# Starting the stores of the edge counts from ScalarE's queue instead of SyncE's

## The edit

For each count, the two stores are issued by ScalarE, directly after that count's evacuation, with a wait of ScalarE for its own evacuation; they leave SyncE's program. What waits for the stores is unchanged. The loads of earlier counts (L438 to L441) are for repeated passes and stay with SyncE.

```diff
@@ SyncE's body of a period
                             for j in range(LASTC if last else BC):
                                 s = j % 2
-                                rows = bass.ds((b * BC + j) * P, P)
                                 if k is not None:
+                                    rows = bass.ds((b * BC + j) * P, P)
                                     sp.wait_ge(counted, at(k, NC_, b * BC + j - 1))
                                     sp.sem_inc(sp_step, 1)
                                     sp.dma_start(before[s], count32[rows, :]).then_inc(before_in[s], 16)
-                                sp.wait_ge(staged, at(k, NC_, b * BC + j + 1))
-                                sp.sem_inc(sp_step, 1)
-                                sp.dma_start(count32[rows, :], stage32[s]).then_inc(stored[s], 16)
-                                sp.dma_start(count16[rows, :], stage16[s]).then_inc(stored[s], 16)
                                 if j == 1 and not first:
                                     store_turned(b - 1, 1 - i)
@@ ScalarE
+                        def store_counts(b, j):
+                            s = j % 2
+                            rows = bass.ds((b * BC + j) * P, P)
+                            act.wait_ge(staged, at(k, NC_, b * BC + j + 1))
+                            act.sem_inc(act_step, 1)
+                            act.dma_start(count32[rows, :], stage32[s]).then_inc(stored[s], 16)
+                            act.dma_start(count16[rows, :], stage16[s]).then_inc(stored[s], 16)
+
@@ ScalarE's body of a period
                             evacuate(b, 0)
+                            store_counts(b, 0)
                             if not first:
                                 take_turned(b - 1, 1 - i, prev_hb, BC - 1)
                             evacuate(b, 1)
+                            store_counts(b, 1)
                             take_turned(b, i, hb, 0)
                             widen(b, i, hb, 1)
                             evacuate(b, 2)
+                            store_counts(b, 2)
                             take_turned(b, i, hb, 1)
                             if not first:
                                 exponents(b - 1, 1 - i)
                             evacuate(b, 3)
+                            store_counts(b, 3)
...
                             for j in range(4, BC):
                                 evacuate(b, j)
+                                store_counts(b, j)
                                 take_turned(b, i, hb, j - 1)
```

More of the change, by code:

```diff
@@ L311, in phase_edges @@
                      "spread_out", "picked", "top_out", "spread_made", "expanded", "logit_made", "exped", "multed", "messaged", "merged",
-                     "key_step", "shift_step", "logit_step", "merge_step", "pool_step", "sp_step", "other_step", "gather_reset", "wins_step", "passes_ready")
+                     "key_step", "shift_step", "logit_step", "merge_step", "pool_step", "sp_step", "other_step", "gather_reset", "act_step", "wins_step", "passes_ready")
             (hot, counted, staged, turned_ps, turned_out, dmask_made, outside_made, scored, maxed, emask_ps, emask_out,
              spread_out, picked, top_out, spread_made, expanded, logit_made, exped, multed, messaged, merged,
-             key_step, shift_step, logit_step, merge_step, pool_step, sp_step, other_step, gather_reset, wins_step, passes_ready) = (sem("l_" + n) for n in names)
+             key_step, shift_step, logit_step, merge_step, pool_step, sp_step, other_step, gather_reset, act_step, wins_step, passes_ready) = (sem("l_" + n) for n in names)
             rec_in = [sem(f"l_rec_in{i}") for i in range(2)]
```

## What the kernel has to compute

```python
h = jnp.maximum(_layernorm(x, axis=-1), 0.0)
# attention layer, 4 heads of 32
h = (x @ W).reshape(n, H, C)
e = leaky_relu(alpha_src[src] + alpha_dst[dst], 0.2)
ee = jnp.exp(e - segment_max(e, dst)[dst])
alpha = ee / (segment_sum(ee, dst)[dst] + SM_EPS)
out = segment_sum(h[src] * alpha[:, :, None], dst)
...
# the later layers, each with sums of this form
out = segment_sum(msgs, dst)          # msgs = rows of h at src, scaled
```

## The kernel as it stood

| | before |
|---|---|
| median of three runs | 1991.84 us |
| lowest, highest | 1987.28, 1992.39 us |
| the profiled execution, its own time | 1986.52 us |
| its span | 1984.8 us |
| TensorE busy (matmuls) | 1375.2 us, 69% |
| VectorE busy | 1060.4 us, 53% |
| GpSimd busy | 897.7 us, 45% |
| ScalarE busy | 710.3 us, 36% |
| stores of counts, 196 each of 196.0 KB and 98.0 KB | begun at 107.4 to 1284.3 us |

### One profiled run, no edit

One profiled execution on the slowest core, in us unless ns is written; L12 is line 12 of the kernel. 1 busy time (PEld: TensorE's weight loads), 2 busy tenths in 40 slices (PEclk: granted clock), 3 DMA queues, 4 the chain that ended last, 5 costly groups with the idle time before them and its releaser, 6 DMA issues. The chain is left out here.

```text
span 1984.8 us, 29886 instructions
## 1 busy us (share of the span) xinstructions
PE 1375.2 (69%) x8773; PEld 912.9 (46%) x8773; DVE 1060.4 (53%) x3264; ACT 710.3 (36%) x1449; POOL 897.7 (45%) x917
## 2 busy tenths in 40 slices
PE   2056677766667666666777777626999499499896
PEld 2035555555555555555555555513433344344443
DVE  6356666667666666666767677565004510620402
ACT  4044444444444444444444444406742300300000
POOL 2277777777777777777777777210000000000000
PEclk9578888888888888888888888867988799799898
DMA  5245555445444555554544445303520154154452
GB/s 137 64 103 126 124 124 124 123 123 126 124 123 125 130 130 134 130 130 124 124 122 123 122 124 127 87 2 130 196 72 0 65 174 158 65 179 154 162 197 70
DMA packets 238104, 237.09 MB, mean 119 GB/s; under 512 B 147528, under 2 KB 206789, under 8 KB 237901
## 3 DMA queue, kind: packets, MB, share of 16 engines
q1 hardware_dynamic: 209699, 176.60, 29.6%
q0 software_dynamic: 28352, 59.86, 14.0%
HBM read 152.49 MB, written 83.85 MB: 119 GB/s over the span
## 5 line engine op out<-in xcount | busy, mean ns | idle before, releaser
L509 POOL DMA_INDIRECT arena<-table,arena x882 | 860.1, 975 | 338.5 <-issue 263.4
L581 PE MATMUL psum<-ident,arena 128*128 128x128 f32 x882 | 262.8, 389 | 331.1 <-ACT arena L701 331.1
L1068 PE MATMUL psum<-arena 128*128 128x512 bf16 (+2 forms) x2100 | 407.3, 355 | 13.7 <-issue 13.1
L581 PEld LDWEIGHTS psum<-ident,arena 128*128 128x128 f32 x882 | 177.4, 201 | 382.3 <-ACT arena L701 284.3
L884 DVE TENSOR_SCALAR arena<-arena 128x392 bf16<-128x392 int16 x980 | 326.3, 333 | 0.0
L685 ACT ACTIVATE arena<-psum 128x392 f32<-128x392 f32 x196 | 98.4, 502 | 631.4 <-PE psum L562 518.9
L1068 PEld LDWEIGHTS psum<-arena 128*128 (+2 forms) x2100 | 186.2, 98 | 228.1 <-issue 21.1
L889 DVE TENSOR_REDUCE arena<-psum 128x1 f32<-128x1152 f32 x98 | 132.8, 1356 | 244.2 <-PE psum L582 241.0
L883 DVE TENSOR_SCALAR arena<-arena 128x128 bf16<-128x128 int16 x980 | 248.4, 253 | 4.3 <-PE psum L562 3.9
L582 PE MATMUL psum<-arena 128*128 128x128 bf16 x882 | 248.0, 291 | 0.0
L562 PE MATMUL psum<-arena 128*128 128x392 bf16 x980 | 232.4, 376 | 0.0
(11 more groups left out here) (258 smaller groups left out, 1306.8 us busy)
## 6 DMA issues: line engine op xcount, KB each, us to landing
count<-arena SPq DMA_DIRECT2D x196, 196.0 KB
arena<-turned SPq DMA_DIRECT2D x48, 784.0 KB, 4.3
arena<-count SPq DMA_DIRECT2D x48, 784.0 KB, 4.3
count<-arena SPq DMA_DIRECT2D x196, 98.0 KB
turned<-arena SPq DMA_DIRECT2D x24, 784.0 KB
arena<-table,arena POOLq DMA_INDIRECT x882
arena<-dst_rec SPq DMA_DIRECT2D x98, 72.0 KB
arena<-cnt_rec SPq DMA_DIRECT2D x196, 5.0 KB
```

Of the source, the lines that this page charges most:

```text
L509: gp.indirect_dma_start(slot[i][:, g * TA + t_, 0:HC], None, table, bass.IndirectOffsetOnAxis(arec[i].bitcast(I32)[:, g, t_, 0:1], 0)).the ...
L581: pt.matmul(o, wide_logit[g % 2][:, t_, :], ident[:, :], is_transpose=True, start=True, stop=False)
L1068: ins = pt.matmul(psum[:, c, 0:cw], part_of(part), ring[i][0:rows, c0:c0 + cw], start=first and part == 0, stop=last and part == 2)
```

## Timing with the edit

Run time went up by 11.7%.

| | before | after |
|---|---|---|
| median | 1990.55 us (4 runs) | 2222.68 us (4 runs) |
| lowest, highest | 1987.28, 1992.39 us | 2220.34, 2223.77 us |
| the profiled execution, its own time | 1986.52 us | 2220.34 us |
| its span | 1984.8 us | 2218.6 us |
| first and last 196.0 KB store of counts begun | 107.4, 1283.9 us | 107.7, 1517.4 us |

The time is 1.1167 of the time before, 95% interval 1.1147 to 1.1186: about 232 us more. All of it lies in the edge loop. From the first of these stores to the last the loop takes 1409.7 us instead of 1176.5 (233 us more); what follows the last store takes 701.2 us instead of 700.9.

A forecast was written before the change was run, and what follows sets the result against it. The TensorE, VectorE and ScalarE cycle was taken to bound the edge loop; delays of 2.2, 1.2 and 1.1 less 0.5 us made 4.0 per period, 96 over 24, a third absorbed, 64 added to 1992: 2056 us (1985 to 2105).

The forecast's parts named there:

- What bounds the loop: Edge loop: TensorE, VectorE and ScalarE work in a cycle (waits 331.1 and 241.0 us), so delayed widening mostly delays it.
- The price of a pair: ScalarE waiting for its own evacuation, then issuing two stores, before its next work: about 1.1 us, as on SyncE.
- The gain: Third evacuation of a period, no longer waiting for a store behind SyncE's record loads: 1.6 us earlier, some 35 us total.
- the third widening hides behind VectorE's work: Before a period's third widening ScalarE's added delay costs nothing, hidden behind VectorE's work; no share of the 4.0 us per period.
- a third of the 96 us to be absorbed too: Of 96 us added delay (4.0 us per period over 24), a third was taken as absorbed, leaving about 64 us.

## Review

### Why the prediction was wrong

The kernel takes 232 us more. The main cause: for each count ScalarE waits until its own evacuation has landed and issues two stores before it goes on. That makes its next work 1.27 us later, and in six of the eight places of a period (one block of the edge loop) the loop waits for what comes next in ScalarE's program. Those 7.7 us make most of the 10.0 us by which the period grows (48.0 to 58.0). With the same stores on the same queue, issued behind the work that others wait for, the kernel took 1945.5 us against 1986.8 before; with the stores left on SyncE and ScalarE held 1.10 us by two copies in place of each pair it took 2143.6 us, in one run.

The prediction had the direction and this mechanism, and forecast 2056 us (1985 to 2105), 64 us more than before or 2.7 us per period. Point by point:

- What bounds the loop. It said that TensorE, VectorE and ScalarE hand work round in a cycle in which a late widening delays nearly everything. That held: TensorE's wait for the widening rose from 331.1 to 429.7 us, VectorE's for the scores from 241.0 to 378.4.
- The price of a pair. It took 1.1 us, from SyncE's rows, counted from the end of the evacuation to the end of the second issue. On ScalarE that stretch is 1.15 us. But before the change the taking of the turned counts began 0.12 us ahead of that end, beside the last instruction of the evacuation, and now it can't, so it is 1.27 us later.
- The gain. It expected the third evacuation 1.6 us earlier, since its store is no longer held back by SyncE's record loads. In the changed kernel 0.81 us is left. With only the first of the eight pairs moved to ScalarE it was 1.5 us (from 6.97 to 5.46 us behind the second widening) and the kernel took 1962.9 us, so the size was right; slower TensorE work ahead of that evacuation took the rest.
- The step that failed first: "the third widening hides behind VectorE's work". VectorE's next maximum did hide it. But TensorE goes from those scores to the messages and the fifth count in its own order, with no wait for that maximum, so the fifth evacuation came later by the full delay: 1.27 us, and 0.71 us of slower matmuls.
- The other step that failed: "a third of the 96 us to be absorbed too", 1.3 us per period for which no wait was named. Only the first and the fifth pair are absorbed, all but 0.15 us, and the sum had left these out already. The one wait in the other six places that can take up a delay is that of the third evacuation for its store, and the prediction had counted it as the gain: with the copies it was gone too, with no store moved, because ScalarE came later.
- Two terms that were missing. The first, and the largest of all, is TensorE's clock: TensorE waits more and runs at a lower granted clock (0.74 instead of 0.85 from 500 to 1100 us), which is 1.93 us per period in three stretches of its work and some 2.6 us with the slower work ahead of the third evacuation. (The 0.6 us are an estimate: from the second widening to the next maximum it is 4.39 us instead of 4.13, and from there to the third evacuation 1.77 instead of the 1.40 that it took with the stores issued later.) With matmuls that nobody reads put into TensorE's waits the clock was 0.86 and the kernel took 2141.7 us in one run, with ScalarE's holds unchanged. The second: the second store of the second pair takes 1.26 us to issue instead of about 0.35, because SyncE begins its 784 KB store of the turned block 1.87 us earlier; the taking behind it is 2.31 us later instead of 1.27, so 1.04 us per period. With SyncE's store begun later the issue took 0.36 us and the kernel 2179.1 us.

The sum as measured, per period: six holds 7.7, the long issue 1.0, the first pair 0.15, slower TensorE 2.6, less 1.4 gained at the third evacuation, which makes 10.0 us. (How the last two share what is left of the sum is the estimate above.) Over 23 to 24 periods this is 230 to 240 us; 232 were measured. Of the 7.3 us per period by which this is more than the forecast, the clock makes 2.6, the third that was not absorbed 1.3, the third widening 1.3, the long issue 1.0, and the price of the pairs 0.8; the rest is the first pair and the smaller gain.

The Trainium skill, "DMA: Bandwidth & Descriptors", section "Issuing engines are not separate DMA queues", says that starting DMAs from several engines saves only the time that the sequencer spends on starting them. Here the trace agrees that this time moves with the stores: their 392 issues took 176.1 us on SyncE before and 161.5 us on ScalarE after, where in six places of a period other engines waited for what comes behind them.

### What to carry to other kernels

Here an issue of a DMA was work of the engine that issued it, and where the engine had first to wait for its own result, it stood empty meanwhile: price it by the whole gap in the issuing engine's rows, and place it behind what others wait for and ahead of a wait of its own. A store that stands behind other work in its queue can be moved alone: here one pair of eight brought 24 us, and all eight in the right places 41 us. In a loop of engines that wait for each other, don't grant absorbed time without naming the wait that absorbs it, and look at what longer waits do to TensorE's clock.

### What the runs showed of the hardware that was not expected

- The issue of a store was long while a large transfer had just been begun, on the same queue or on another. On ScalarE's queue it took 1.13 to 1.53 us in all 24 periods in which SyncE's 784 KB store of the turned block began 1.87 to 2.20 us earlier, against 0.34 to 0.40 in most others; with that store begun at another time, 0.36. In the kernel before, where both were SyncE's, the next issue took 1.54 to 2.77 us in the 22 periods in which it began 1.6 to 2.9 us after that store: as a rule the earlier it began, the longer it took, and it ended 4.2 to 5.1 us after the store's beginning in all of them. In the two in which it began over 6 us after, it took 0.34 us. The Trainium skill, "Perfetto Trace Analysis", section "DMA Instruction — HWDGE (DVE, Sync)", says that the block that makes the descriptors is shared and locked for one issuer at a time, and that the profiler's window holds the wait for the lock. The runs agree that one queue's transfer can hold up an issue of another. But a lock held while the store of the turned block is itself issued doesn't explain it: in the changed kernel that row lasts 0.41 us, an issue of ScalarE that begins 1.37 us after its start takes 0.34 us, and the next, at 1.87 us, is the long one. What holds it stays open.
- ScalarE's issue ran beside its own ACTIVATE (one pass of ScalarE over a tile) when it didn't have to wait for it: with the stores behind the taking and the widening, the trace shows issues that begin 0.36 us into a taking of 0.61 us and 0.39 us into a widening of 1.18 us, neither of which is delayed. What held ScalarE in the changed kernel was the wait for its own evacuation together with the issue, not the issue alone.
- Added matmuls made the changed kernel faster: 81 us came off when TensorE filled its waits (one run), with the granted clock from 500 to 1100 us up from 0.74 to 0.86.
